# Running sums of an attention layer from two float32r parts, kept in PSUM along each sequence

### Which function is being tuned?

```python
pos_cos, pos_sin = cos(pos_phases[:L]), sin(pos_phases[:L])          # L x 256, same for both sequences
pos_values = x @ Wpv + bpv
pos_mem_cos = cumsum(pos_cos * pos_values, axis=1)
pos_mem_sin = cumsum(pos_sin * pos_values, axis=1)
pos_ret = (pos_cos * pos_mem_cos + pos_sin * pos_mem_sin) / sqrtD
key_ph = tanh(x @ Wk + bk) * pi
key_cos, key_sin = cos(key_ph), sin(key_ph)
kv_values = x @ Wkv + bkv
gh = gelu(concat([x, shift1(x)], -1) @ Wg1 + bg1)
value_gates = sigmoid(gh @ Wg2 + bg2)
kv_mem_cos = cumsum(shift1(key_cos) * kv_values * value_gates, axis=1)
kv_mem_sin = cumsum(shift1(key_sin) * kv_values * value_gates, axis=1)
gate_cumsum = maximum(cumsum(value_gates, axis=1), 1.0)
kv_ret = (key_cos * kv_mem_cos + key_sin * kv_mem_sin) / (sqrt(gate_cumsum) * sqrtD)
bw = softmax(gelu(x @ Wb1 + bb1) @ Wb2 + bb2)
blended = bw[..., 0:1] * pos_ret + bw[..., 1:2] * kv_ret
out = x + (layernorm(blended) * ln_g + ln_b) @ Wo + bo
```

### What does the change do?

The terms `u` are split in two float32r parts: ScalarE writes the high part (`high_terms`), GpSimd writes the low one as the difference (`low_terms`). TensorE keeps the sums in their two PSUM banks along a whole sequence. For each tile it first adds the terms of the tile before with the matrix `rest` (ones below the triangle), which turns each row's running sum into the full sum up to that tile's end, and then this tile's terms with the triangle `upto`. Each of the two steps has four float32r matmuls of 512 columns (two banks, two parts). No carry is copied. As a bank can hold one sequence only, the chunks go through one sequence and then the other, and the phases of the positions are loaded, reduced and turned into cosines and sines for each chunk. Some steps of ScalarE's list change places.

```diff
-    chunks = seqs * length // CA
+    per_seq = length // CA
+    chunks = seqs * per_seq
...
+    upto, rest = (sb(f"a_{n}", [P, P], F32R) for n in ("upto", "rest"))
...
-    carry = sb("a_carry", [P, seqs, 4 * D])
+    u_hi, u_lo = (sb(f"a_{n}", [P, 2, 4 * D], F32R) for n in ("u_hi", "u_lo"))
...
-        j, b = divmod(n, seqs)
+        b, j = divmod(n, per_seq)
...
-        return 16 * (3 + 4 * (n // seqs))
+        return 16 * 4 * (n // 2 + 1)
...
         def load_phases(n):
-            j = n // seqs
-            if n % seqs == 0:
-                if j:
-                    sp.wait_ge(cs_done, j)
-                sp.dma_start(ph[:, :].rearrange("p (t d) -> p t d", t=TA),
-                             rows_of(w["phases"], slice(j * CA, (j + 1) * CA))).then_inc(ph_in, 16)
+            j = n % per_seq
+            if n:
+                sp.wait_ge(cs_done, n)
+            sp.dma_start(ph[:, :].rearrange("p (t d) -> p t d", t=TA),
+                         rows_of(w["phases"], slice(j * CA, (j + 1) * CA))).then_inc(ph_in, 16)
...
@@ -194,7 +197,9 @@
                 sp.dma_start(dst, src).then_inc(keysh_in[slot], 16)
             if j:
                 sp.wait_ge(key_end_in[b], 16 * j)
-                sp.dma_start(keysh[0:1, slot, 0, :, :], key_end[0:1, b, :, :]).then_inc(keysh_in[slot], 16)
+            else:
+                sp.wait_ge(constants, 1)
+            sp.dma_start(keysh[0:1, slot, 0, :, :], key_end[0:1, b, :, :]).then_inc(keysh_in[slot], 16)
...
             if has(n + 2):
                 if n + 2 > 0:
                     load(n + 2)
-                load_phases(n + 2)
             if has(n + 1):
+                load_phases(n + 1)
                 shift_keys(n + 1)
...
-        for b in range(seqs):
-            G.memset(keysh[0:1, b, 0, :, :], 0.0)
-        G.memset(zeros[:, :], 0.0)
-        G.memset(carry[:, :, :], 0.0).then_inc(constants, 1)
+
+        G.memset(key_end[:, :, :, :], 0.0)
+        G.memset(zeros[:, :], 0.0).then_inc(constants, 1)
...
+        def low_terms(n, t):
+            g = n * TA + t
+            i = g % 2
+            pool.wait_ge(u_hi_done, g + 1)
+            G.tensor_tensor(u_lo[:, i, :], u[:, i, :], u_hi[:, i, :].bitcast(F32), ALU.subtract).then_inc(u_lo_done, 1)
...
         for n in range(-2, chunks + 1):
+            if has(n):
+                low_terms(n, 0)
             if has(n - 1):
                 root(1, n - 1)
             if has(n):
+                low_terms(n, 1)
                 gather_terms(n, 0)
             if has(n + 2):
                 root(0, n + 2)
             if has(n):
+                low_terms(n, 2)
                 gather_terms(n, 1)
+                low_terms(n, 3)
                 gather_terms(n, 2)
...
         def sums(n, t):
-            j, b, _ = where(n)
+
             g = n * TA + t
-            i = g % 2
-            first = j == 0 and t == 0
-            pe.wait_ge(u_done, g + 1)
-            pe.wait_ge(weights_in, 16 * N_WEIGHTS)
-            pe.wait_ge(constants, 1)
+            first = g % (per_seq * TA) == 0
+            pe.wait_ge(upto_done, 1)
             if g:
                 pe.wait_ge(prod_done, g)
-            for h in range(2):
-                mm = T.matmul(cbank[h][:, :], tri[:, :], u[:, i, h * 512:(h + 1) * 512], start=True, stop=first)
             if not first:
                 for h in range(2):
-                    mm = T.matmul(cbank[h][:, :], last_row[:, :], carry[:, b, h * 512:(h + 1) * 512], start=False, stop=True)
+                    for part in (u_hi, u_lo):
+                        mm = T.matmul(cbank[h][:, :], rest[:, :], part[:, (g - 1) % 2, h * 512:(h + 1) * 512], start=False, stop=False,
+                                      skip_group_check=True)
+                mm.then_inc(rest_pe, 1)
+            pe.wait_ge(u_lo_done, g + 1)
+            for h in range(2):
+                for part in (u_hi, u_lo):
+                    mm = T.matmul(cbank[h][:, :], upto[:, :], part[:, g % 2, h * 512:(h + 1) * 512], start=first and part is u_hi,
+                                  stop=part is u_lo, skip_group_check=True)
             mm.then_inc(sums_pe, 1)
...
+                pe.wait_ge(gcum_done, n)
...
-                mm = T.matmul(bank[:, 0:TA], last_row[:, :], gcum[:, (n - seqs) % 4, TA - 1:TA].to_broadcast([P, TA]),
...
-                src = xT[:, (n - seqs) % 4, part, :, CA:CA + 1].bitcast(F32) if j else zeros[:, :].unsqueeze(2)
+                src = xT[:, (n - 1) % 4, part, :, CA:CA + 1].bitcast(F32) if j else zeros[:, :].unsqueeze(2)
...
-        def keep_carry(n, t):
+        def high_terms(n, t):
             g = n * TA + t
-            b = n % seqs
-            act.wait_ge(sums_pe, g + 1)
-            for h in range(2):
-                op = S.copy(carry[96:128, b, h * 512:(h + 1) * 512], cbank[h][96:128, :])
-            op.then_inc(carry_done, 1)
+            act.wait_ge(u_done, g + 1)
+
+            if g >= 2:
+                seq_tiles = per_seq * TA
+                if (g - 1) % seq_tiles == 0:
+                    act.wait_ge(sums_pe, g - 1)
+                else:
+                    act.wait_ge(rest_pe, g - 1 - (g - 1) // seq_tiles)
+            S.copy(u_hi[:, g % 2, :], u[:, g % 2, :]).then_inc(u_hi_done, 1)
...
         def waves(n):
-            j, slot = n // seqs, n // seqs % 2
-            if n % seqs:
-                return
-            act.wait_ge(clamp_done, j + 1)
+            slot = n % 2
+            act.wait_ge(clamp_done, n + 1)
             S.activation(turns[:, :], ph[:, :], ACT.Abs).then_inc(ph_abs_done, 1)
             four = lambda a: a.rearrange("p (t d) -> p t d", t=TA)
-            act.wait_ge(ph_abs_done, j + 1)
+            act.wait_ge(ph_abs_done, n + 1)
             act.wait_ge(bias_done, 8)
-            if j >= 2:
-                act.wait_ge(prod_done, (j - 1) * seqs * TA)
+            if n >= 2:
+                act.wait_ge(prod_done, (n - 1) * TA)
             S.activation(cs[:, slot, :, 1, :], four(ph[:, :]), ACT.Sin)
             S.activation(cs[:, slot, :, 0, :], four(turns[:, :]), ACT.Sin, bias=half_pi[:, :], scale=-1.0).then_inc(cs_done, 1)
...
         for n in range(-2, chunks + 1):
+            if has(n):
+                high_terms(n, 0)
             if has(n + 1):
                 turn_x(n + 1)
             if has(n):
-                keep_carry(n, 0)
+                high_terms(n, 1)
             if has(n + 1):
                 keys(n + 1)
             if has(n):
-                keep_carry(n, 1)
+                high_terms(n, 2)
             if has(n + 1):
                 gating(n + 1)
-                key_waves(n + 1)
             if has(n - 1):
                 turn_blend(n - 1)
             if has(n + 1):
+                key_waves(n + 1)
+            if has(n):
+                high_terms(n, 3)
+            if has(n + 1):
                 gate_exp(n + 1)
-            if has(n):
-                keep_carry(n, 2)
-                keep_carry(n, 3)
             if has(n + 1):
                 waves(n + 1)
 
     def dve_program(dve):
+        dve.wait_ge(weights_in, 16 * N_WEIGHTS)
+        V.tensor_copy(upto[:, :], tri[:, :])
+        V.tensor_tensor(rest[:, :], ones[:, :], tri[:, :], ALU.subtract).then_inc(upto_done, 1)
...
         def terms(n, t):
-            j = n // seqs
             g = n * TA + t
             i = g % 2
             bank = pbank[i]
             twice = lambda v: v.unsqueeze(1).to_broadcast([P, 2, D])
             dve.wait_ge(values_pe, g + 1)
-            dve.wait_ge(cs_done, j + 1)
+            dve.wait_ge(cs_done, n + 1)
             dve.wait_ge(gate_done, n + 1)
             dve.wait_ge(keysh_in[n % 2], keysh_count(n))
             if g >= 2:
-                dve.wait_ge(sums_pe, g - 1)
-            V.tensor_tensor(u[:, i, 0:2 * D].rearrange("p (s d) -> p s d", s=2), cs[:, j % 2, t, :, :],
+                dve.wait_ge(u_lo_done, g - 1)
+            V.tensor_tensor(u[:, i, 0:2 * D].rearrange("p (s d) -> p s d", s=2), cs[:, n % 2, t, :, :],
                             twice(bank[:, 0:D]), ALU.mult)
             V.scalar_tensor_tensor(u[:, i, 2 * D:4 * D].rearrange("p (s d) -> p s d", s=2), twice(bank[:, D:2 * D]),
                                    gates[:, n % 2, t:t + 1], keysh[:, n % 2, t, :, :], ALU.mult, ALU.mult).then_inc(u_done, 1)
...
         def back(n, t):
-            j = n // seqs
             g = n * TA + t
             i = g % 2
-            dve.wait_ge(carry_done, g + 1)
+            dve.wait_ge(sums_pe, g + 1)
             if g >= 2:
                 dve.wait_ge(ret_done, g - 1)
-            V.tensor_tensor(prod[:, i, 0, :, :], cbank[0][:, :].rearrange("p (s d) -> p s d", s=2), cs[:, j % 2, t, :, :], ALU.mult)
+            V.tensor_tensor(prod[:, i, 0, :, :], cbank[0][:, :].rearrange("p (s d) -> p s d", s=2), cs[:, n % 2, t, :, :], ALU.mult)
             V.tensor_tensor(prod[:, i, 1, :, :], cbank[1][:, :].rearrange("p (s d) -> p s d", s=2),
```

(48 more changed lines are left out.)

### What does the profiler show before the change?

How to read it: one execution, slowest core, us unless ns; L and a number is a source line. 1 busy time by engine, 2 the same in 40 slices (tenths; PEclk the granted TensorE clock), 3 DMA queues, 4 the chain that set the end, 5 groups by cost and what they waited for, 6 DMA issues and landing times. The chain is left out here.

```text
span 3577.0 us, 91251 instructions
## 1 busy us (share of the span) xinstructions
PE 3185.3 (89%) x31284; PEld 2739.2 (77%) x31284; DVE 3098.0 (87%) x15084; ACT 2120.2 (59%) x4411; POOL 1901.8 (53%) x1694
## 2 busy tenths in 40 slices
PE   5999999963599999999999999999999999999988
PEld 3666666642488888888888888888888888888878
DVE  5666666646999999999999999999999999999971
ACT  3444444422666666666666766666666666766662
POOL 1333333333466665556556666666555555666664
PEclk9999999985699889888888988998998888988988
DMA  2111111103333333333333333333333333333332
GB/s 64 48 54 54 54 54 53 42 30 135 137 118 119 112 105 119 116 105 105 105 105 120 124 119 118 118 106 104 126 110 105 105 105 113 124 123 117 113 115 96
DMA packets 132329, 356.85 MB, mean 100 GB/s; under 512 B 13866, under 2 KB 61610, under 8 KB 129453
## 3 DMA queue, kind: packets, MB, share of 16 engines
q1 hardware_dynamic: 131868, 351.03, 30.0%
HBM read 309.01 MB, written 25.17 MB: 93 GB/s over the span
## 5 line engine op out<-in xcount | busy, mean ns | idle before, releaser
L1196 PE MATMUL b_ps_a<-b_wup,b_hid 128*128 128x256 f32 x4096 | 955.8, 379 | 1.5 <-POOL b_hid L1020 1.5
L1185 PE MATMUL b_ps_h<-b_xT_hi,b_wd_split 128*128 128x256 f32 x4096 | 934.4, 312 | 21.3 <-ACT b_hid L1336 20.5
L1196 PEld LDWEIGHTS b_ps_a<-b_wup,b_hid 128*128 128x128 f32 x4096 | 744.3, 190 | 85.7 <-POOL b_hid L1020 1.7
L1020 POOL TENSOR_TENSOR b_hid<-b_hid,b_gates 128x512 f32<-128x512 f32 x512 | 662.2, 1296 | 228.8 <-ACT b_hid L1336 228.8
L1185 PEld LDWEIGHTS b_ps_h<-b_xT_hi,b_wd_split 128*128 128x128 f32 x4096 | 705.5, 201 | 37.0 <-issue 26.5
L1315 ACT ACTIVATE b_ohq<-b_q_no,b_minus_qid 80x128 f16<-80x128 f16 x2048 | 648.7, 391 | 1.0
L1110 PE MATMUL b_ps_s<-b_ohr,b_ohq 80*128 80x32 f16 x16384 | 452.9, 185 | 173.5 <-issue 132.2
L1001 POOL TENSOR_SCALAR b_rstd<-b_mv 128x2 f32<-128x2 f32 x64 | 140.6, 2197 | 870.6 <-DVE b_mv L1375 870.6
L1185 PE MATMUL b_ps_h<-b_xT_lo,b_wd_split 128*128 128x256 f32 x2048 | 597.8, 292 | 0.0
L1110 PEld LDWEIGHTS b_ps_s<-b_ohr,b_ohq 80*128 80x128 f16 x16384 | 444.2, 102 | 182.4 <-issue 138.9
L1336 ACT ACTIVATE b_hid<-b_ps_h 128x512 f32<-128x512 f32 x512 | 303.9, 594 | 373.0 <-PE b_ps_h L1185 372.9
(11 more groups left out here) (192 smaller groups left out, 5534.4 us busy)
## 6 DMA issues: line engine op xcount, KB each, us to landing
b_wd_split<-wd_parts SPq DMA_DIRECT2D x512, 512.0 KB, 3.8
a_keysh<-a_key SPq DMA_DIRECT2D x16, 896.0 KB, 5.4
a_x<-in_x SPq DMA_DIRECT2D x16, 512.0 KB, 5.0
x_between<-a_y SPq DMA_DIRECT2D x16, 512.0 KB, 3.2
b_x<-x_between SPq DMA_DIRECT2D x32, 256.0 KB, 2.8
wd_parts<-b_wd_split SPq DMA_DIRECT2D x16, 512.0 KB, 3.1
b_x1t<-x_between SPq DMA_DIRECT2D x32, 256.0 KB, 5.4
out<-b_y SPq DMA_DIRECT2D x32, 256.0 KB, 5.5
```

Of the source, the lines that this page charges most:

```text
L1020: G.tensor_tensor(hid[:, p % 4, :, :], hid[:, p % 4, :, :], gates[:, 2 * p:2 * p + 2, :], ALU.mult).then_inc(mix_done, 1)
L1185: mm = T.matmul(hbank[p % 2][:, j * C:(j + 1) * C], a, c, start=i == 0, stop=i == len(parts) - 1)
L1196: mm = T.matmul(abank[:, t * D:(t + 1) * D], hid[:, p % 4, j, t * P:(t + 1) * P], wup[:, 2 * p + j, :], start=p == 0 and j == 0 and t == 0 ...
```

### What were the times without the change?

| | |
|---|---|
| median of 3 runs | 3576.75 us (3570.31 to 3582.39) |
| the profiled execution | 3578.76 us, span 3577.0 us |
| granted TensorE clock, mean | 0.887 |
| busy over the span: TensorE, its weight load | 3185.3 us (89%), 2739.2 us (77%) |
| VectorE, ScalarE, GpSimd | 3098.0 us (87%), 2120.2 us (59%), 1901.8 us (53%) |
| attention | roughly the first 780 us |

### Faster or slower?

Slower: a run takes 0.97% more time than it did.

| | before | after |
|---|---|---|
| median | 3577.37 us | 3610.16 us |
| ratio to before, 95% interval | | 1.0097 (1.0084 to 1.0110) |
| span of the profiled execution | 3577.0 us | 3608.3 us |
| chunk, from logits to logits (first of VectorE's short operations on `z`, chunks 3 to 14) | (678.4 - 183.8) / 11 = 45.0 us | (707.0 - 183.0) / 11 = 47.6 us |
| last store of the attention starts | 800.5 us | 830.7 us |

The logits are three numbers per token (`a_z`, 128x12 for a chunk), from which VectorE makes the gate and the two blend weights. The kernel became 1% slower. The last store of the attention comes 30.2 us later, and the span is 31.3 us longer: nearly the whole loss lies in the attention, 2.7 us in a chunk.

A forecast was written before the change was run, and what follows sets the result against it. TensorE was taken to bound the attention: 142 us less there, some 40 us returned by the relay, VectorE a second limit near 38 or 39 us. Chunks of about 39 instead of 44 us, 77 us less, gave 3500 us (3455 to 3548).

The forecast's parts named there:

- TensorE is busy for 97.83 of 100 us, so it sets the pace: Attention: TensorE bounds the stage, against VectorE at 68.14, ScalarE at 43.43 and GpSimd at 39.13 of 100 us.
- 9 us in a chunk: TensorE's sums in the attention: 9 us less in each of 16 chunks of about 44 us.
- The relay costs 3.4 us: First tile of a chunk: terms reach TensorE some 3.4 us later, through ScalarE (about 1.06 us) and GpSimd (about 2.35 us).
- 40 us return: TensorE's waits for first-tile terms: `rest` hides 1 us of the delay, so some 40 us of the saving are lost.
- VectorE comes near 32 us of a chunk: Attention: VectorE's work rises from 68 of 100 us to near 32 us of a chunk with added phase reductions.
- a second limit at 38 or 39 us: Attention chunk: VectorE's in-order waits for logits, exponentials and GpSimd make it a second limit close to 38 or 39 us.
- GpSimd's 64 subtractions, 150 us: GpSimd in the attention: 64 subtractions for the low parts, 150 us in all, fit into its idle time.
- Eight more phase reductions cost VectorE 46 us: VectorE in the attention: eight more reductions, of 3 x 1.225 us plus three lighter passes, about 46 us in all.
- The way to the other side: Attention: the longer relay stalls TensorE at every tile, kernel about 3590 us; slower by over 0.3% had chance 0.06.
- the 154 us of stalls: TensorE in the slower case: stalls at every tile from the longer relay, 64 x 2.4 = 154 us.
- the 142 us saved: TensorE's sums: 263.0 us of float32 matmuls replaced by 504 float32r matmuls of about 121 us, 142 us less.

### Why was the prediction wrong?

The prediction was 3500 us (3455 to 3548), and the kernel took 3610.16 us.

The main cause of the measured outcome: the new sums put a relay over ScalarE and GpSimd, 4.5 us, between VectorE's terms of a chunk's first tile and TensorE's sums of it, in a loop that every chunk passes through once; from that loop they took only 1.4 us of TensorE's time. A second path in the same chunk, from VectorE's phase reduction over ScalarE's high part and gelu to TensorE's gating, is as long. The chunk went from 45.0 to 47.6 us. With TensorE waiting for the high part alone and the third tile's high part moved behind the gelu, which clears the second path, the kernel took 3585.86 us, so 24 us of the loss of 33 us came back. With the float32 sums and the carry put back and only the sequences' order and the phases as changed, it took 3580.08 us: the order and the phases cost 6 us, the new sums, with the order of ScalarE's list that goes with them, about 30 us.

Point by point:

- *TensorE is busy for 97.83 of 100 us, so it sets the pace, and what is taken from it, 9 us in a chunk, is gained but for what the relay returns.* This is the step that failed. The reading of the busy share was right and the inference was not. The matmuls did become cheap: the sums of one tile take 2.0 us where they took 3.6 us, both at full clock. But two of the four tiles' sums lie where TensorE, once it has less to do, waits for VectorE: behind the logits, while the loop goes from the logits to the terms of the next chunk (19.3 us in the mean before, 18.8 us after). There the saving became idle time, 71.4 us of waits for the low part in 500 us. A run with 18 more matmuls in 14 of the 16 chunks, put into these waits (4.28 us of work in the chunk where it was read), took 3612.02 us, within the noise of the 3610.16 us without them. What the loop holds of TensorE, from the sums of the first tile to the logits, fell in the mean from 25.6 us to 24.3 us only. The 9 us themselves were too many: TensorE's busy time fell from 486.50 to 421.03 us in 500 us, which is from 43.8 to 40.1 us in a chunk, as matmuls that the change does not touch ran at half clock behind the stalls (those of the keys took 72.2 us in the attention instead of 55.7 us).
- *The relay costs 3.4 us, of which `rest` hides 1 us, so 40 us return.* The operations were well sized (1.04 us for the high part, 2.43 us for the low one), but the subtraction waits for GpSimd's addition of the input, and the relay is 4.5 us. Nothing of it is hidden: `rest` fills TensorE's time, not the loop's, and the relay is as long in a chunk with `rest` (4.5 us) as in the one without (4.6 us). And the cost was set against the 9 us of the step above, where it should have been set against 1.4 us: 4.5 - 1.4 - 0.4 (VectorE's part) = 2.7 us in the mean of the chunks.
- *VectorE comes near 32 us of a chunk and becomes a second limit at 38 or 39 us.* VectorE's busy time came out at 390.77 us of 500, or 37.2 us of a chunk of 47.6 us. Its waits did not shrink beside it as if they were slack. They are waits for the other engines of the same loop: for the exponentials (43.2 us in 500), GpSimd's sums (33.9 us) and the logits (24.4 us). Adding such waits to a smaller chunk gives no bound; the path from logits to logits does.
- *GpSimd's 64 subtractions, 150 us, fit into its idle time.* They take 155.3 us and fit, but they are not free. With the float32 sums back, so without the subtractions, VectorE was busy for 32.2 us in a chunk with all the added reductions in place; beside the subtractions it was busy for 37.2 us. These 5 us stand at nothing in the prediction.
- *Eight more phase reductions cost VectorE 46 us.* They do: with the float32 sums back VectorE's busy time went from 29.4 to 32.2 us in a chunk, some 44 us in 16 chunks. But beside the relay they cost the kernel nothing: with half of the reductions left out it took 3610.16 us, the same. They lengthen the second path: VectorE reduces the phases ahead of the third tile's terms, ScalarE turns those into the high part and loads a table before the gelu that TensorE's gating needs. With the relay shortened and the reductions kept it was this path that held the time (3608.30 us); with the relay shortened and half of the reductions left out the kernel took 3590.31 us.
- *The way to the other side was seen, with about the right time (3590 us), and as a stall at every tile.* The stall came at one tile of each chunk, 11 times in 500 us; that was enough, as only 1.4 us of the saving that it was set against lay in the loop. The time is near by luck, since neither the 154 us of stalls nor the 142 us saved came about. A chance of 0.06 for it was far too small: the trace before already showed that TensorE's sums at 427.10 us waited 1.39 us for the terms, which says that TensorE's chain was tied to VectorE's at that point and any delay there is passed on.
- *Not in the prediction: the clock.* In one chunk (logits at 420.0 us) TensorE idled 8.10 us ahead of the first tile's sums, its granted clock went from 1.00 to 0.50, and the next twelve matmuls of the keys took 2.93 us against 1.70 us at a clock of 1.00; with those of the sums, the half clock took back about 2.2 us of the loop's TensorE stretch there; over 500 us the mean clock fell from 0.97 to 0.88. The Trainium skill, page "TensorE: Matmul & The Clock Gate", section "HAM oscillation — how this bites in real kernels", says that idle gaps of TensorE bring its clock down and make the matmuls behind them slower; this trace agrees for the stall shown, and shows half clock behind busy stretches too (0.50 from 453 to 456 us in the kernel before, with TensorE busy all the time). With 18 more matmuls in the stall the clock rose to 0.92 and no time came back while the second path stood; what the clock is worth with both paths open was not tried.

What stays open: with TensorE waiting for ScalarE's high part alone and the second path cleared the kernel is still 0.29% (0.19 to 0.39%) slower than before, though TensorE has less to do. The half clock behind the stalls (the twelve matmuls of the keys still take 2.93 us in nearly every chunk there) and VectorE's operations that became slower beside GpSimd (37.7 us busy in a chunk there, 32.2 us with the float32 sums) are the candidates; no run tells them apart. Nor was the changed order of ScalarE's and GpSimd's lists run without the shorter relay, so the 24 us are not divided between the two.

### What carries over to other kernels?

An engine that is 98% busy in a software pipeline may still be only one part of a loop over several engines: before crediting a saving on it, follow one chunk from a step to the same step in the next chunk and count only what lies on that path, and count every new hop on it in full. A wait of 1 or 2 us, once in every chunk, ahead of the step that will come later is a sign that the step is on the loop. When a cut of one path gives nothing, look for the wait that took its place and cut both; here the shorter relay alone and half the phase reductions alone gave 0 us, and both gave 20 us.

### What did the runs show of the hardware?

Some of VectorE's short operations became several times longer while GpSimd worked. One on 128x4 elements, the denominators of the gates, took 170 ns each time in the kernel before and mostly 906 ns after (minimum, median and maximum in ns; first before, then after):

```profile
L709 DVE TENSOR_SCALAR a_den<-a_z x16: 170/170/171, 60.6 to 729.7; 128x4 f32<-128x4 f32 x16
```

```profile
L730 DVE TENSOR_SCALAR a_den<-a_z x16: 170/906/908, 57.3 to 759.4; 128x4 f32<-128x4 f32 x16
```

It begins inside GpSimd's subtraction and ends with it, as the timeline of the kernel after shows (423.73 + 2.36 = 426.09 us, 425.20 + 0.91 = 426.11 us):

```profile
423.73 2.36 POOL L253 TENSOR_TENSOR a_u_lo<-a_u,a_u_hi 128x1024 fp32r<-128x1024 f32 x1 [6.46 <-ACT a_u_hi L503]
...
425.20 0.91 DVE L730 TENSOR_SCALAR a_den<-a_z 128x4 f32<-128x4 f32 x1 [4.55 <-ACT a_z L545]
```

The blends, 547 ns each in the mean before, took 889 ns after, and the phases' subtraction 1662 ns instead of 694 ns. The Trainium skill, page "SBUF — State Buffer", section "Who interferes with whom", says that VectorE and GpSimd share one pair of ports and that the later of two contending instructions blocks until the other is done; the two ends 0.02 us apart agree with it. The operations of 906 ns stand on the loop itself, between the logits and the terms, so work moved to an idle GpSimd was not free for VectorE.
